# Relational graph layer and scanned feed-forward on eight cores: adjacency loaded by converting GpSimd transfers, with another order of the ramp

## The chip, the cores and the metric

The kernel runs on all 8 cores of one Trainium2 chip. Each core takes 2 of the 16 graphs, and the cores exchange nothing. The time is that of the slowest core, in microseconds (us), from the chip's own clock.

## What is computed

`x` is (16, 512, 128), the adjacency (16, 512, 512) holds an integer relation, and the four relations have one weight matrix each. Cut to what matters:

```python
xn = _layernorm(x)
masks = (relation[None] == rel_ids[:, None, None, None])       # R = 4
h = einsum('rbnm,bmd->rbnd', masks, xn)
x = x + einsum('rbnd,rdo->bno', h, weight) + gnn_bias

h = _layernorm(x)
for _ in range(30):
    h = h + 0.01 * tanh(h)
    h = h * sigmoid(h)                                          # silu
    h = layernorm(h) * ln_w + ln_b
    h = h @ W.T + b
x = x + h
```

## The kernel before

A core has two graphs (batches) b = 0 and 1, each of T = 4 tiles of 128 nodes. The 512 target nodes of a graph are cut in two chunks of 256, so there are C = 4 chunks: 0 and 1 belong to batch 0, 2 and 3 to batch 1. x and the adjacency of a chunk are loaded in two halves (two of the four tiles of source nodes each), the half chunk being one contiguous block of 256 KB in HBM.

The kernel is written by hand, engine by engine: each engine has a list of instructions in a fixed order, and semaphores couple them. It has two parts.

The ramp. SP issues the loads in order: x of batch 0, the adjacency of chunks 0 and 1, x of batch 1, the weights, the constants, the adjacency of chunks 2 and 3 (L221 to L232). ScalarE converts the int32 adjacency into bf16 (`convert`, L391). VectorE takes the statistics of x (L459, L464), GpSimd raises the variance to -1/2 (L254), VectorE normalises (L476) and splits x into two f16 parts, x_hi (L484) and x_lo (L487), and compares the adjacency with 1 to 4, which makes the masks (L496 by halves for chunks 0 and 1, L503 for chunks 2 and 3). TensorE multiplies both parts of x by the masks (L313, 4 relations x 4 tiles x 2 parts = 32 matmuls a chunk), ScalarE copies the sums out (L401), TensorE multiplies them by the four weights (L323). There is one PSUM buffer for each relation, so relation r of the next chunk waits for the copy of relation r of the last. VectorE adds x (`add_x`, L517) and takes statistics, GpSimd makes rstd (L260), VectorE normalises (L527). Beside it TensorE prepares the scaled matrix (`prepare_w2`, L292) and VectorE splits the bias into three bf16 parts (L549 to L559), which SP lays into one tile.

The scan. Each chunk runs through 30 steps of tanh (ScalarE, L412), u (VectorE, L602), silu twice, once straight for the statistics (ScalarE, L417) and once on the transposed u (transpose TensorE L336, ScalarE L422), statistics and scale (VectorE L459, L615), var and rstd (GpSimd L269, L273; var of chunks 0 and 1 on VectorE, L621), product and bias (TensorE L345, L354). The tables `ORDER` fix the order in which each engine serves the four chunks; `DONE` says how many steps of each stage are written out by hand in the ramp before `run_scan` takes over.

Of the kernel before, what the change touches and what calls it, by code (L numbers as in the profile page):

```python
# [5 lines left out]
ALU = mybir.AluOpType  # L6
# [37 lines left out]
DONE = {  # L44
    "tanh": (2, 1, 1, 0), "u": (2, 1, 1, 0), "silu": (1, 1, 1, 0), "stats": (1, 1, 1, 0), "var": (1, 1, 1, 0),
    "rstd": (1, 1, 1, 0), "turn": (1, 1, 0, 0), "silu_T": (1, 1, 0, 0), "product": (1, 1, 0, 0),
    "scale": (1, 1, 0, 0), "bias": (1, 0, 0, 0),
}
# [7 lines left out]
def build(nc, x, adj_t, gnn_weight, columns, rows, out):  # L56
# [18 lines left out]
    with ExitStack() as ctx:  # L75
# [20 lines left out]
        x1 = sb("x1", [P, B, T, D])  # L96
        adj_in = sb("adj_in", [P, C, T, OWN], I32)
        adjT = sb("adjT", [P, C, T, OWN], BF16)
# [66 lines left out]
        s_lo = sem("s_lo")  # L165
        s_conv = sems("s_conv", C)
        s_masks = sems("s_masks", C)
# [43 lines left out]
        @block.sync  # L211
        def _(sp):
            def load_x(b, half):
                own = slice(half * HT, (half + 1) * HT)
                sp.dma_start(x1[:, b, own], x[b, half]).then_inc(s_x[b][half], 16)

            def load_adj(c, half):
                own = slice(half * HT, (half + 1) * HT)
                sp.dma_start(adj_in[:, c, own], adj_t[c, half]).then_inc(s_adj[c][half], 16)

            for half in range(HALVES):  # L221
                load_x(0, half)
            for c in range(CPB):
                for half in range(HALVES):
                    load_adj(c, half)
            for half in range(HALVES):
                load_x(1, half)
            sp.dma_start(wg[:, :, :], gnn_weight).then_inc(s_wg, 16)
            sp.dma_start(consts[:, :], columns).then_inc(s_consts, 16)
            for c in range(CPB, C):  # L230
                for half in range(HALVES):
                    load_adj(c, half)  # L232

            for i in range(3):
                sp.wait_ge(s_split, 2 * i + 1)
                if i == 0:
                    sp.wait_ge(s_ones, 3)
                sp.dma_start(bias3[i:i + 1, :], part[i][:, :]).then_inc(s_bias3, 16)
            for c in LAST_ORDER:
                sp.wait_ge(s_sum[c], 1)  # L240
                sp.dma_start(chunk_of(out, c), chunk_of(x1, c)).then_inc(s_out, 16)
            sp.wait_ge(s_out, 16 * C)

        @block.gpsimd
        def _(pool):
            nc.gpsimd.memset(minus_half[:, :], -0.5).then_inc(s_const, 1)
            pool.wait_ge(s_const, 1)

            def graph_rstd1(b):

                for half in range(HALVES):
                    own = slice(half * HT, (half + 1) * HT)
                    pool.wait_ge(s_var1, b * HALVES + half + 1)
                    nc.gpsimd.tensor_tensor(rstd1[:, b, own], var1[:, b, own], minus_half[:, 0:HT], ALU.pow)\  # L254
                        .then_inc(s_rstd1, 1)
# [24 lines left out]
            step_rstd(1, 0)  # L280
            step_var(2, 0)
            step_rstd(2, 0)
            graph_rstd2(3)
            run_scan("pool", {"var": step_var, "rstd": step_rstd})

        @block.tensor
        def _(pe):
# [39 lines left out]

            pe.wait_ge(s_ones, 3)
            for _ in range(WARM_UP):
                nc.tensor.matmul(warm_ps, ones3[:, :], ones3[:, :].unsqueeze(1).broadcast_to([P, T, P]),  # L330
                                 start=True, stop=True)
            def step_turn(c, step):
# [16 lines left out]
            def step_bias(c, step):  # L349

                pe.wait_ge(s_scaled[c], step + 1)
                if step == 0:
                    pe.wait_ge(s_bias3, 48)
                nc.tensor.matmul(h_ps[c], ones3[:, :], bias3[:, :].unsqueeze(1).broadcast_to([P, TPC, D]),  # L354
                                 start=False, stop=True, skip_group_check=True).then_inc(s_h[c], 1)

            for half in range(HALVES):
                for r in range(R):
                    sum_masks(0, r, [half])
# [8 lines left out]
            for r in range(R):  # L368
                times_weights(1, r)
            step_turn(0, 0)  # L370
            sum_masks(3, 0, range(HALVES))
            for r in range(R):
                times_weights(2, r)
            step_product(0, 0)
            for r in range(1, R):
                sum_masks(3, r, range(HALVES))
            step_turn(1, 0)
            step_bias(0, 0)
            for r in range(R):
                times_weights(3, r)  # L380
            step_product(1, 0)
            run_scan("pe", {"turn": step_turn, "product": step_product, "bias": step_bias})

        @block.scalar
        def _(act):
# [4 lines left out]

            def convert(c):  # L391

                for half in range(HALVES):
                    own = slice(half * HT, (half + 1) * HT)
                    act.wait_ge(s_adj[c][half], 16)
                    nc.scalar.activation(adjT[:, c, own], adj_in[:, c, own], ACT.Identity).then_inc(s_conv[c], 1)  # L396

# [32 lines left out]
            for r in range(R):  # L430
                copy_h(1, r)
            for r in range(R):
# [4 lines left out]
            copy_h(3, 0)  # L437
            step_tanh(1, 0)
            step_silu(1, 0)
            copy_h(3, 1)  # L440
            copy_h(3, 2)
            step_tanh(2, 0)
            copy_h(3, 3)
            step_tanh(0, 1)
            step_silu(2, 0)
            step_silu_T(1, 0)
            run_scan("act", {"tanh": step_tanh, "silu_T": step_silu_T, "silu": step_silu})

        @block.vector
        def _(dve):  # L450
# [29 lines left out]
            def split_x(b, half):  # L480

                own = slice(half * HT, (half + 1) * HT)
                dve.wait_ge(s_xn, b * HALVES + half + 1)
                nc.vector.tensor_scalar(x_hi[:, b, own], xn[:, b, own], SPLIT_SCALE, None, ALU.mult)\  # L484
                    .then_inc(s_hi, 1)
                dve.wait_ge(s_hi, b * HALVES + half + 1)
# [3 lines left out]

            def compare(c, half):

                dve.wait_ge(s_conv[c], half + 1)
                own = slice(half * HT, (half + 1) * HT)
                for r in range(R):
                    nc.vector.tensor_scalar(masks[:, c, r, own], adjT[:, c, own], float(r + 1), None,  # L496
                                            ALU.is_equal).then_inc(s_masks[c], 1)

            def compare_all(c, relations):

                dve.wait_ge(s_conv[c], HALVES)
                for r in relations:
# [169 lines left out]
```

## Time and profile before

| | us |
|---|---|
| median of 3 runs | 172.02 (171.5 to 172.09) |
| profiled execution, its own time | 172.37 |
| its span, slowest core (core 1) | 170.6 |
| spans of all cores | 169.0 to 170.6 |
| busy: VectorE, TensorE, ScalarE, GpSimd | 155.1, 145.9, 132.3, 104.1 |

The span runs from the first to the last instruction of a core; the remaining 1.8 us of the time lie around it. A row of a timeline has the start in us, the busy time in us, engine, line and operation, what is written and read, and in brackets how long the engine had been idle and what ended that. Rows of consecutive equal instructions are merged (x4).

### The profile page before, as it was taken

The page shows a single profiled execution, that of the slowest core. Times are in us where ns is not written, and L with a number is a line of the kernel's source. Part 1 is how long each engine was busy: PE and PEld are TensorE (multiplying, and loading weights), DVE is VectorE, ACT ScalarE, POOL GpSimd, SP SyncE. Part 2 cuts the span into 40 slices and gives each one's busy share as a digit, 9 for nine tenths or more (in the row PEclk, how much of TensorE's full clock was granted, in tenths as well). Part 3 has the DMA queues.
Part 4 walks back from the last instruction along what each step waited for, and adds up shares of the span by engine and source line. Part 5 has one row for each costly group of instructions (what it writes and reads, how often), then busy time and mean ns, then how long its engine had stood idle before and what let it go on. Part 6 is the DMA issues. An engine that isn't in the chain of part 4 may idle for free.

```text
span 170.6 us, 3394 instructions; the slowest of 8 cores (169.0 to 170.6 us)
## 1 busy us (share of the span) xinstructions
PE 145.9 (86%) x1048; PEld 116.8 (68%) x1048; DVE 155.1 (91%) x507; ACT 132.3 (78%) x386; POOL 104.1 (61%) x193
## 2 busy tenths in 40 slices
PE   6799979869888888888888998888888889888881
PEld 2379869757776776777777777777677677777750
DVE  2799976878999999999999999999999999999992
ACT  3458332567899999999999999999999999999960
POOL 1202333445777777777777777777777777777751
PEclk9999999987999999999999999999999999999999
DMA  4991000000000000000000000000000000000002
GB/s 78 284 299 66 2 0 0 4 2 0 0 0 6 2 0 0 0 4 0 2 2 4 0 0 0 0 4 0 2 0 0 6 0 0 0 8 0 0 31 92
DMA packets 2708, 3.82 MB, mean 22 GB/s; under 512 B 385, under 2 KB 1538, under 8 KB 2690
## 3 DMA queue, kind: packets, MB, share of 16 engines
q1 hardware_dynamic: 2688, 3.61, 7.2%
q8 instruction: 8, 0.13, 0.3%
q14 instruction: 10, 0.08, 0.2%
q10 hardware_dynamic: 2, 0.00, 0.0%
HBM read 3.08 MB, written 0.52 MB: 21 GB/s over the span
## 4 chain that ended last, share of the span: by engine, by line
DVE 74%; PE 9%; issue 6%; POOL 3%; DMA 3%; ACT 2%; SPq 0%; POOLq 0%; DVEq 0%
DVE psum L615 28%; DVE stats L459 23%; DVE u L602 16%; PE psum L313 4%; DMA adj_in<-adj_t 3%; PE psum L323 2%; POOL rstd L260 2%; PE psum L345 2%; DVE var L621 1%; POOL rstd L273 1%; PE psum L336 1%; ACT tanh_out L412 1%; DVE h L527 1%; DVE x L510 1%; DVE masks L496 1%
## 5 line engine op out<-in xcount | busy, mean ns | idle before, releaser
L273 POOL TENSOR_TENSOR rstd<-var,minus_half 128x2 f32<-128x2 f32 x120 | 83.8, 698 | 40.3 <-DVE var L621 35.3
L345 PE MATMUL psum<-w,vT 128*128 128x128 f32 x480 | 78.0, 286 | 0.5 <-ACT vT L422 0.5
L345 PEld LDWEIGHTS psum<-w,vT 128*128 128x128 f32 x480 | 63.6, 193 | 5.5 <-ACT vT L422 1.4
L336 PE MATMUL psum<-consts,u 128*128 128x128 f32 x240 | 49.3, 289 | 17.3 <-DVE u L602 17.3
L615 DVE TENSOR_TENSOR psum<-psum,rstd 128x256 f32<-128x256 f32 x120 | 51.5, 429 | 1.1 <-POOL rstd L273 0.8
L459 DVE BATCH_NORM_STATS2 stats<-v 128x6 f32<-128x256 f32 x120 | 50.9, 424 | 1.3 <-ACT v L417 1.3
L422 ACT ACTIVATE vT<-psum 128x256 f32<-128x256 f32 x120 | 45.9, 383 | 7.6 <-PE psum L336 1.7
L417 ACT ACTIVATE v<-u 128x256 f32<-128x256 f32 x120 | 49.6, 413 | 2.5 <-DVE u L602 2.5
L412 ACT ACTIVATE tanh_out<-psum 128x256 f32<-128x256 f32 x116 | 44.2, 381 | 6.8 <-PE psum L354 6.0
L336 PEld LDWEIGHTS psum<-consts,u 128*128 128x128 f32 x240 | 27.5, 143 | 30.5 <-DVE u L602 30.0
L602 DVE SCALAR_TENSOR_TENSOR u<-tanh_out,psum 128x256 f32<-128x256 f32 x116 | 47.2, 407 | 0.3
L354 PE MATMUL psum<-bias,ones 128*128 128x256 bf16 x120 | 33.7, 281 | 1.5 <-DVE psum L615 1.5
L354 PEld LDWEIGHTS psum<-bias,ones 128*128 128x128 bf16 x120 | 11.8, 98 | 6.6 <-DVE psum L615 2.5
L269 POOL TENSOR_SCALAR var<-stats 128x2 f32<-128x2 f32 x60 | 13.0, 217 | 3.1 <-DVE stats L459 3.0
L313 PE MATMUL psum<-masks,x_hi 128*128 128x256 f16 x64 | 12.2, 273 | 1.3 <-DVE masks L496 1.3
L313 PE MATMUL psum<-masks,x_lo 128*128 128x256 f16 x64 | 12.2, 273 | 0.0
L621 DVE TENSOR_SCALAR var<-stats 128x2 f32<-128x2 f32 x60 | 10.2, 169 | 2.1
L260 POOL TENSOR_TENSOR rstd<-var,minus_half 128x2 f32<-128x2 f32 x4 | 4.6, 1160 | 8.6 <-DVE var L464 8.6
L401 ACT ACTIVATE hT<-psum 128x256 f32<-128x256 f32 x16 | 5.6, 380 | 5.1 <-PE psum L313 5.0
L254 POOL TENSOR_TENSOR rstd<-var,minus_half 128x2 f32<-128x2 f32 x4 | 2.7, 695 | 10.4 <-DVE var L464 10.4
L396 ACT ACTIVATE adjT<-adj_in 128x512 bf16<-128x512 int32 x8 | 5.0, 630 | 5.0 <-DMA adj_in<-adj_t 4.7
L313 PEld LDWEIGHTS psum<-masks,x_hi 128*128 128x128 f16 x64 | 6.0, 98 | 3.3 <-DVE masks L496 2.5
(41 smaller groups left out, 61.3 us busy)
## 6 DMA issues: line engine op xcount, KB each, us to landing
adj_in<-adj_t SPq DMA_DIRECT2D x8, 256.0 KB, 6.3
x<-x SPq DMA_DIRECT2D x4, 128.0 KB, 5.4
out<-x SPq DMA_DIRECT2D x4, 128.0 KB, 1.9
wg<-gnn_weight SPq DMA_DIRECT2D x1, 256.0 KB, 6.8
consts<-columns SPq DMA_DIRECT2D x1, 193.0 KB, 6.5
bias<-part SPq DMA_DIRECT2D x3, 0.2 KB, 1.6
ffn_bias<-rows ACTq DMA_DIRECT2D x1, 0.5 KB
```

The lines of the kernel that those rows point to most:

```text
L269: nc.gpsimd.tensor_scalar(var[:, c], stats[:, c, :, 2], D * EPS, None, ALU.add).then_inc(s_var[c], 1)
L273: nc.gpsimd.tensor_tensor(rstd[:, c], var[:, c], minus_half[:, 0:TPC], ALU.pow)\
L313: last = nc.tensor.matmul(hT_ps[r], part_of_x[:, b, i, :], masks[:, c, r, i, :], start=(i == 0 and part_of_x is x_hi), stop=(i == T - 1 an ...
L336: last = nc.tensor.transpose(uT_ps[c][:, t, :], u[:, c, t, :], ident)
L345: last = nc.tensor.matmul(h_ps[c][:, t, :], vT[:, c, t, :], w2[:, :], start=(t == 0), stop=(t == TPC - 1))
L354: nc.tensor.matmul(h_ps[c], ones3[:, :], bias3[:, :].unsqueeze(1).broadcast_to([P, TPC, D]), start=False, stop=True, skip_group_check=True ...
L412: nc.scalar.activation(tanh_out[:, c], src, ACT.Tanh).then_inc(s_tanh[c], 1)
L417: nc.scalar.activation(v[:, c], u[:, c], ACT.Silu).then_inc(s_v[c], 1)
L422: nc.scalar.activation(vT[:, c], uT_ps[c], ACT.Silu).then_inc(s_vT[c], 1)
L459: return nc.vector.bn_stats(st.rearrange("p t s -> p (t s)"), src.rearrange("p t d -> p d t"))
L602: nc.vector.scalar_tensor_tensor(out=u[:, c], in0=tanh_out[:, c], scalar=TANH_SHARE, in1=h0[:, c] if step == 0 else h_ps[c], op0=ALU.mult, ...
L615: nc.vector.tensor_tensor(h_ps[c], h_ps[c], over_features(rstd[:, c]), ALU.mult)\
```

## The change

- The int32 tile `adj_in` and the eight conversions by ScalarE go. GpSimd's queue issues the eight loads of half chunks itself, from int32 in HBM into the bf16 tile `adjT`: two ahead of everything, one after each of the two pows of batch 0 (`load_adj(1, 0)` between them), and the four of chunks 2 and 3 ahead of the pows of batch 1. The compares wait for the transfers.
- SP issues x of both batches first, then the weights and constants.
- x_hi of batch 0 is made by ScalarE (`high_part`), that of batch 1 stays on VectorE.
- VectorE normalises the second half of x after two of the four compares of the first half. All compares of chunk 3 come after `normalise_h(0)`, in place of being spread between the small steps of the bias split. `add_gnn_bias`, `add_x` and `step_scale(0, 0)` change places.
- TensorE: the first transpose comes after the weights of chunk 2, the first product between the weights of chunk 3, the transpose of chunk 2 is written out by hand, the bias of chunk 0 comes after it, and six warm-up matmuls of 512 columns (`keep_clock(6)`) stand ahead of the scan.
- `DONE` follows from that: tanh and u of chunk 0 step 1 and others are left to `run_scan`. The tables `ORDER` are as before.

```diff
             def load_x(b, half):
...
-            for half in range(HALVES):
-                load_x(0, half)
-            for c in range(CPB):
+            for b in range(B):
                 for half in range(HALVES):
-                    load_adj(c, half)
-            for half in range(HALVES):
-                load_x(1, half)
+                    load_x(b, half)
             sp.dma_start(wg[:, :, :], gnn_weight).then_inc(s_wg, 16)
             sp.dma_start(consts[:, :], columns).then_inc(s_consts, 16)
-            for c in range(CPB, C):
-                for half in range(HALVES):
-                    load_adj(c, half)
...
+            def load_adj(c, half):
+
+                own = slice(half * HT, (half + 1) * HT)
+                pool.dma_start(adjT[:, c, own], adj_t[c, half]).then_inc(s_adj[c][half], 16)
...
-            for b in range(B):
-                graph_rstd1(b)
+            load_adj(0, 0)
+            load_adj(0, 1)
+            graph_rstd1(0, 0)
+            load_adj(1, 0)
+            graph_rstd1(0, 1)
+            load_adj(1, 1)
+            for c in range(CPB, C):
+                for half in range(HALVES):
+                    load_adj(c, half)
+            for half in range(HALVES):
+                graph_rstd1(1, half)
...
             graph_rstd2(0)
+            graph_rstd2(1)
             step_rstd(0, 0)
-            graph_rstd2(1)
             graph_rstd2(2)
             step_rstd(1, 0)
+            graph_rstd2(3)
             step_var(2, 0)
             step_rstd(2, 0)
-            graph_rstd2(3)
...
+            def keep_clock(count):
+
+                for _ in range(count):
+                    nc.tensor.matmul(warm_ps, ones3[:, :], ones3[:, :].unsqueeze(1).broadcast_to([P, T, P]),
+                                     start=True, stop=True)
...
             for r in range(R):
                 times_weights(1, r)
-            step_turn(0, 0)
             sum_masks(3, 0, range(HALVES))
             for r in range(R):
                 times_weights(2, r)
-            step_product(0, 0)
+            step_turn(0, 0)
             for r in range(1, R):
                 sum_masks(3, r, range(HALVES))
+            times_weights(3, 0)
+            times_weights(3, 1)
+            step_product(0, 0)
+            times_weights(3, 2)
+            times_weights(3, 3)
             step_turn(1, 0)
+            step_turn(2, 0)
             step_bias(0, 0)
-            for r in range(R):
-                times_weights(3, r)
             step_product(1, 0)
+            keep_clock(6)
...
-            def convert(c):
...
+            def high_part(half):
+
+                own = slice(half * HT, (half + 1) * HT)
+                act.wait_ge(s_xn, half + 1)
+                nc.scalar.activation(x_hi[:, 0, own], xn[:, 0, own], ACT.Identity,
+                                     scale=SPLIT_SCALE).then_inc(s_hi, 1)
...
-            convert(0)
-            convert(1)
+            high_part(0)
+            high_part(1)
             for r in range(R):
                 copy_h(0, r)
-            convert(2)
-            convert(3)
...
             normalise_x(0, 0)
             stats_of_x(0, 1)
             split_x(0, 0)
-            compare(0, 0)
+            compare(0, 0, [0, 1])
             normalise_x(0, 1)
+            compare(0, 0, [2, 3])
             split_x(0, 1)
             compare(0, 1)
...
             compare_all(2, range(R))
+            add_gnn_bias(0)
             finish_w()
-            add_gnn_bias(0)
+            add_x(0)
             split_bias(0)
-            add_x(0)
             split_bias(1)
-            compare_all(3, [0])
             next_part(1)
-            compare_all(3, [1])
             split_bias(2)
-            compare_all(3, [2])
             next_part(2)
-            compare_all(3, [3])
             normalise_h(0)
-            add_gnn_bias(1)
-
+            compare_all(3, range(R))
...
             step_u(0, 0)
+            add_x(1)
             step_stats(0, 0)
             step_var(0, 0)
-            add_x(1)
+            add_gnn_bias(1)
             normalise_h(1)
-            step_scale(0, 0)
             add_x(2)
             step_u(1, 0)
+            normalise_h(2)
             step_stats(1, 0)
             step_var(1, 0)
-            normalise_h(2)
             step_u(2, 0)
-            step_u(0, 1)
+            step_scale(0, 0)
+            add_x(3)
             step_stats(2, 0)
-            add_x(3)
-            step_scale(1, 0)
             normalise_h(3)
```

## Rows read from the trace of the kernel before

**Rows 1.** The page of core 1: totals of VectorE, and the chain by engine.

```profile
PE 145.9 (86%) x1048; PEld 116.8 (68%) x1048; DVE 155.1 (91%) x507; ACT 132.3 (78%) x386; POOL 104.1 (61%) x193
...
DVE 74%; PE 9%; issue 6%; POOL 3%; DMA 3%; ACT 2%; SPq 0%; POOLq 0%; DVEq 0%
```

**Rows 2.** The view of all cores: span in us, mean granted TensorE clock.

```profile
core 1: 170.6 us, clock 0.989
...
core 7: 170.1 us, clock 0.989
```

**Rows 3.** Core 7 by stretches: length, busy us (instructions) by engine, clock, DMA share, GB/s.

```profile
5.00:10.00 5.00, 4.48 (x31) 2.83 (x30) 4.68 (x21) 2.52 (x5) 0.69 (x1) 1.00 1.01 249
10.00:20.00 10.00, 9.65 (x86) 8.43 (x85) 8.84 (x33) 5.64 (x15) 1.79 (x3) 1.00 0.34 118
20.00:30.00 10.00, 8.88 (x81) 8.26 (x80) 7.33 (x25) 3.68 (x10) 4.21 (x4) 1.00 0.00 0
30.00:37.00 7.00, 5.26 (x39) 4.26 (x38) 5.35 (x18) 3.85 (x12) 2.92 (x5) 0.98 0.01 4
37.00:41.00 4.00, 4.00 (x22) 3.36 (x21) 3.23 (x10) 2.62 (x9) 2.60 (x6) 0.61 0.00 0
...
45.00:170.10 125.10, 106.83 (x769) 85.92 (x769) 119.88 (x386) 108.59 (x326) 88.45 (x165) 1.00 0.02 6
```

**Rows 4.** Timeline of TensorE on core 7: mask matmuls (L313), weights (L323), transpose (L336).

```profile
6.73 0.39 PE L313 MATMUL psum<-masks,x_hi 128*128 128x256 f16 x2 [0.34 <-DVE masks L496]
...
8.84 0.39 PE L313 MATMUL psum<-masks,x_hi 128*128 128x256 f16 x2 [0.19 <-DVE masks L496]
...
14.09 1.95 PE L323 MATMUL psum<-wg,hT 128*128 128x128 f32 x16
...
20.60 1.95 PE L323 MATMUL psum<-wg,hT 128*128 128x128 f32 x16
23.67 0.44 PE L336 MATMUL psum<-consts,u 128*128 128x128 f32 x2 [1.12 <-DVE u L602]
24.82 1.95 PE L323 MATMUL psum<-wg,hT 128*128 128x128 f32 x16
...
30.00 2.12 PE L323 MATMUL psum<-wg,hT 128*128 128x128 f32 x16
```

**Rows 5.** Timeline of ScalarE on core 7: the first of eight conversions.

```profile
5.72 0.63 ACT L396 ACTIVATE adjT<-adj_in 128x512 bf16<-128x512 int32 x1 [2.99 <-DMA adj_in<-adj_t]
```

**Rows 6.** Timeline of VectorE on core 7.

```profile
5.45 0.28 DVE L484 TENSOR_SCALAR x_hi<-xn 128x256 f16<-128x256 f32 x1
...
6.38 0.90 DVE L496 TENSOR_SCALAR masks<-adjT 128x512 f16<-128x512 bf16 x4 [0.18 <-ACT adjT L396]
7.20 0.59 DVE L476 TENSOR_SCALAR xn<-x,st,rstd 128x128 f32<-128x128 f32 x2
...
14.96 1.42 DVE L503 TENSOR_SCALAR masks<-adjT 128x1024 f16<-128x1024 bf16 x4
...
21.08 0.41 DVE L503 TENSOR_SCALAR masks<-adjT 128x1024 f16<-128x1024 bf16 x1
...
35.33 0.42 DVE L602 SCALAR_TENSOR_TENSOR u<-tanh_out,h 128x256 f32<-128x256 f32 x1 [0.48 <-ACT tanh_out L412]
```

**Rows 7.** Costliest groups on the page: busy us, mean ns of one, idle before.

```profile
L401 ACT ACTIVATE hT<-psum 128x256 f32<-128x256 f32 x16 | 5.6, 380 | 5.1 <-PE psum L313 5.0
```

**Rows 8.** Timeline of TensorE on core 1: the twelve warm-up matmuls.

```profile
1.33 5.24 PE L330 MATMUL psum<-ones 128*128 128x512 bf16 x12 [1.33 <-DVE ones L455]
```

**Rows 9.** The tile x on core 1: its issues, and the time from issue to landing.

```profile
L215 SPq DMA_DIRECT2D x<-x x4: 380/424/526, 0.7 to 4.0; - x4
...
DMA to landing us min/median/max: 2.3/5.4/6.0
```

**Rows 10.** Timeline of GpSimd on core 7: first pow of x, first pow of h.

```profile
3.68 0.69 POOL L254 TENSOR_TENSOR rstd<-var,minus_half 128x2 f32<-128x2 f32 x1 [2.86 <-DVE var L464]
...
19.57 2.47 POOL L260 TENSOR_TENSOR rstd<-var,minus_half 128x2 f32<-128x2 f32 x1 [6.58 <-DVE var L464]
```

More of the change, by code:

```diff
@@ L44 @@
 DONE = {
-    "tanh": (2, 1, 1, 0), "u": (2, 1, 1, 0), "silu": (1, 1, 1, 0), "stats": (1, 1, 1, 0), "var": (1, 1, 1, 0),
-    "rstd": (1, 1, 1, 0), "turn": (1, 1, 0, 0), "silu_T": (1, 1, 0, 0), "product": (1, 1, 0, 0),
-    "scale": (1, 1, 0, 0), "bias": (1, 0, 0, 0),
+    "tanh": (1, 1, 1, 0), "u": (1, 1, 1, 0), "silu": (1, 1, 1, 0), "stats": (1, 1, 1, 0), "var": (1, 1, 1, 0),
+    "rstd": (1, 1, 1, 0), "turn": (1, 1, 1, 0), "silu_T": (1, 0, 0, 0), "product": (1, 1, 0, 0),
+    "scale": (1, 0, 0, 0), "bias": (1, 0, 0, 0),
 }
@@ L96, in build @@
         x1 = sb("x1", [P, B, T, D])
-        adj_in = sb("adj_in", [P, C, T, OWN], I32)
         adjT = sb("adjT", [P, C, T, OWN], BF16)
@@ L165, in build @@
         s_lo = sem("s_lo")
-        s_conv = sems("s_conv", C)
         s_masks = sems("s_masks", C)
@@ L215, in load_x @@
                 sp.dma_start(x1[:, b, own], x[b, half]).then_inc(s_x[b][half], 16)
-            def load_adj(c, half):
-                own = slice(half * HT, (half + 1) * HT)
-                sp.dma_start(adj_in[:, c, own], adj_t[c, half]).then_inc(s_adj[c][half], 16)
-            for half in range(HALVES):
-                load_x(0, half)
-            for c in range(CPB):
+            for b in range(B):
                 for half in range(HALVES):
-                    load_adj(c, half)
-            for half in range(HALVES):
-                load_x(1, half)
+                    load_x(b, half)
             sp.dma_start(wg[:, :, :], gnn_weight).then_inc(s_wg, 16)
             sp.dma_start(consts[:, :], columns).then_inc(s_consts, 16)
-            for c in range(CPB, C):
-                for half in range(HALVES):
-                    load_adj(c, half)
             for i in range(3):
@@ L247, in _, with graph_rstd1 @@
             pool.wait_ge(s_const, 1)
[L249 to L255, printed above, removed]
+            def load_adj(c, half):
+                own = slice(half * HT, (half + 1) * HT)
+                pool.dma_start(adjT[:, c, own], adj_t[c, half]).then_inc(s_adj[c][half], 16)
+            def graph_rstd1(b, half):
+                own = slice(half * HT, (half + 1) * HT)
+                pool.wait_ge(s_var1, b * HALVES + half + 1)
+                nc.gpsimd.tensor_tensor(rstd1[:, b, own], var1[:, b, own], minus_half[:, 0:HT], ALU.pow)\
+                    .then_inc(s_rstd1, 1)
             def graph_rstd2(c):
@@ L326, in times_weights @@
                     last.then_inc(s_y, 1)
[L328 to L331, printed above, removed]
+            def keep_clock(count):
+                for _ in range(count):
+                    nc.tensor.matmul(warm_ps, ones3[:, :], ones3[:, :].unsqueeze(1).broadcast_to([P, T, P]),
+                                     start=True, stop=True)
             def step_turn(c, step):
@@ L355, in step_bias @@
                                  start=False, stop=True, skip_group_check=True).then_inc(s_h[c], 1)
+            pe.wait_ge(s_ones, 3)
+            keep_clock(WARM_UP)
             for half in range(HALVES):
@@ L389, in _ @@
             nc.scalar.activation(warm[:, :], warm[:, :], ACT.Silu).then_inc(s_warm, 1)
-            def convert(c):
[L393 to L396, printed above, removed]
+            def high_part(half):
+                own = slice(half * HT, (half + 1) * HT)
+                act.wait_ge(s_xn, half + 1)
+                nc.scalar.activation(x_hi[:, 0, own], xn[:, 0, own], ACT.Identity,
+                                     scale=SPLIT_SCALE).then_inc(s_hi, 1)
             def copy_h(c, r):
@@ L422, in step_silu_T @@
                 nc.scalar.activation(vT[:, c], uT_ps[c], ACT.Silu).then_inc(s_vT[c], 1)
-            convert(0)
-            convert(1)
+            high_part(0)
+            high_part(1)
             for r in range(R):
                 copy_h(0, r)
-            convert(2)
-            convert(3)
-            for r in range(R):
-                copy_h(1, r)
+            copy_h(1, 0)
+            copy_h(1, 1)
+            copy_h(1, 2)
+            copy_h(1, 3)
             for r in range(R):
@@ L438, in _ @@
             step_tanh(1, 0)
+            copy_h(3, 1)
             step_silu(1, 0)
-            copy_h(3, 1)
             copy_h(3, 2)
@@ L443, in _ @@
             copy_h(3, 3)
-            step_tanh(0, 1)
             step_silu(2, 0)
-            step_silu_T(1, 0)
             run_scan("act", {"tanh": step_tanh, "silu_T": step_silu_T, "silu": step_silu})
@@ L482, in split_x @@
                 own = slice(half * HT, (half + 1) * HT)
-                dve.wait_ge(s_xn, b * HALVES + half + 1)
-                nc.vector.tensor_scalar(x_hi[:, b, own], xn[:, b, own], SPLIT_SCALE, None, ALU.mult)\
-                    .then_inc(s_hi, 1)
+                if b > 0:
+                    dve.wait_ge(s_xn, b * HALVES + half + 1)
+                    nc.vector.tensor_scalar(x_hi[:, b, own], xn[:, b, own], SPLIT_SCALE, None, ALU.mult)\
+                        .then_inc(s_hi, 1)
                 dve.wait_ge(s_hi, b * HALVES + half + 1)
@@ L489, in split_x, with compare @@
                     .then_inc(s_lo, 1)
-            def compare(c, half):
-                dve.wait_ge(s_conv[c], half + 1)
+            def compare(c, half, relations=range(R)):
+                dve.wait_ge(s_adj[c][half], 16)
                 own = slice(half * HT, (half + 1) * HT)
-                for r in range(R):
+                for r in relations:
                     nc.vector.tensor_scalar(masks[:, c, r, own], adjT[:, c, own], float(r + 1), None,
@@ L499, in compare_all @@
             def compare_all(c, relations):
-                dve.wait_ge(s_conv[c], HALVES)
+                for half in range(HALVES):
+                    dve.wait_ge(s_adj[c][half], 16)
                 for r in relations:
```

## The prediction, made blind

> **What bounds the kernel now.** I read the engine totals and the chain that ended last first [rows 1]. VectorE is busy 91% of the span and holds 74% of the chain, so the end moves only when VectorE gets less to do or stands idle for less. Then the spans of the cores [rows 2]: the slowest is core 1 with 170.6 us; core 7 (170.1) has an undisturbed ramp, so I walk through that one. Its table by stages [rows 3] shows where VectorE is idle. From 45 us on it is busy 119.88 of 125.10, by a fixed order that the change leaves alone apart from how it is entered. Before 5 us it waits for the first x. Between 5 and 41 us it is idle 0.32 + 1.16 + 2.67 + 1.65 + 0.77 = 6.6 us. The ramp change can win out of these 6.6 us, plus any work it takes off VectorE. What holds VectorE there is TensorE: it gets its first mask at 6.73, its second half at 8.84, and works nearly without a break to 22.4 (20.60 and 1.8 of weights, [rows 4]). So two things set the ramp's end: when TensorE starts, and what it stops for.
>
> **Conversions and x_hi.** The eight conversions cost ScalarE 0.63 us each [rows 5], but only those of the first chunk lie on the path: the first compare on core 7 waited 0.18 us for one [rows 6]. All others lie beside TensorE's and VectorE's work, so taking them away is worth about nothing by itself. x_hi of batch 0 goes from VectorE (0.28 us at 5.45, about 0.33 from start to start, [rows 6]) to ScalarE, where an operation of 256 columns takes 0.38 [rows 7]. The first lies under the statistics of the second half of x, which VectorE does until 5.45, so x_lo can start at about 5.5 and the first compare at 5.9, against 6.38. The second x_hi stands behind the remaining half of the compares. First compare of the second half: 5.9 + 0.82 (four compares, 7.20 less 6.38) + 0.63 (normalise) + 0.35 + some handing over = 7.8 to 7.9; TensorE needs some 0.3 from there and starts its second half at 8.1, against 8.84 [rows 4].
>
> **TensorE walked forward if nothing else is late.** 48 mask matmuls took 8.84 to 14.09, 0.109 each; the weights of a chunk 1.8 [rows 4].
> - From 8.1: 48 matmuls to 13.4, weights of chunk 0 to 15.2, w2 to 15.8. Before, 17.1 (20.60 less 32 x 0.109): there 1.2 lay between the weights' end at 15.9 and chunk 2, twice what w2 itself takes, because ScalarE's copies of chunk 1 stood behind the conversions of chunks 2 and 3. Gained 1.3.
> - Chunk 2: 32 x 0.109 to 19.3, weights of chunk 1 to 21.1, against 22.4. Its masks need VectorE, which compares chunk 2 in 1.42 [rows 6] and, as x of batch 1 is not later than before, is done by 16.4.
> - Chunk 3, relation 0: before, TensorE stood 1.12 for the u of the first transpose [rows 4]. Now the transpose comes after the weights of chunk 2. The masks of chunk 3 are compared only after normalise_h(0); add_x(0) at 17.2 to 18.1, five small bias steps, the rstd on GpSimd (0.69 alone, [rows 10]) and the normalisation put the first of them at about 20.3, ahead of TensorE's 21.1. Sum of chunk 3 relation 0 to 22.0, weights of chunk 2 to 23.8, against 26.6 (24.82 + 1.8). Gained 2.8.
> - Transpose 0.3, three relations 2.6, weights of chunk 3 and one product 2.2: 28.9, against 32.1 (30.00 + 2.12, [rows 4]). Gained 3.2.
> From there the order add_x(3), statistics, rstd, normalise, tanh, u is unchanged and took 3.2 us before (u of chunk 3 at 35.33, [rows 6]), so it lands at 32.1. The extra transposes by hand, and add_gnn_bias and add_x moved on VectorE, fill stretches in which VectorE was idle (2.67 of 10 us between 20 and 30): priced at nothing under that cover, and each up to its own 0.4 to 0.7 us without it.
>
> **keep_clock(6).** Between 37 and 41 us the granted clock was 0.61 on core 7, about half of the time at the lower level of 1.2 GHz, after TensorE had been idle 1.7 us between 30 and 37; VectorE was idle 0.77 there [rows 3]. The 12 warm-up matmuls took 5.24 us at the lower level, 0.44 each [rows 8]; six cost 1.3 us at the full clock and 2.6 at the lower one. They are queued ahead of the transpose of chunk 0 step 1, and product 2 and bias 1 are behind that. u of that step is ready at about 30.5 and the matmuls end at 31.4, so up to 0.9 is lost and up to 0.8 of idle time is won back. Between +0.9 and -0.8; I take -0.2. The sum so far is 3.4 us gained.
>
> **The GpSimd queue.** No row shows a transfer issued by GpSimd. Two transfers go out between 0.8 and 3.68, when GpSimd was idle: nothing lost, if each takes under 1.4. Below that sit 0.42 (an issue by SP, [rows 9]) and 0.69 (a pow on GpSimd, [rows 10]); above it 2.47. That last is the row that matters: the rstd at 19.57 took 2.47 instead of 0.69 while VectorE ran its compares, and ended 0.55 after the last of them (21.08 + 0.41, [rows 6]). GpSimd was locked out for the whole run of compares. The third transfer falls beside normalise_x(0), the fourth beside the compares of chunk 0, and the fifth to eighth stand ahead of the rstd of batch 1, which normalise_x(1) awaits. I take 0.7 to 1.0 for each while VectorE leaves room, and a lockout of about 1 us in total on the path, between 0 (walk above) and 2.5 (next part), nearer to the lower because VectorE, once it starves, stands idle and lets GpSimd through. The Trainium skill, SBUF — State Buffer, Summary: rules for kernel authors, speaks against the change by the same road: descriptors of a GpSimd-issued DMA can't be written while VectorE runs a two-port mode. By that rule the rival "locked out" below is the case. The Trainium skill, DMA: Bandwidth & Descriptors, Specifications, names about 1 us to the first byte on this queue against 0.6 on SP's, which would put the first half chunk 0.4 later; no row shows it.
>
> The transfers still read 256 KB each from HBM, while the DMA engines are at a share of 1.01 between 5 and 10 us [rows 3], so the arrivals should not be faster than before. x now shares turns with the adjacency instead of running ahead of it; x and the first half chunk together are the same bytes, so I leave the first landing where it was (5.72, the conversion's start on core 7, [rows 5]), just under the 5.9 of the walk. Later than that counts one to one.
>
> **Sum.** 3.4 gained, 1.0 given back: 2.4. The profiled execution took 172.37 (span 170.6 and 1.8 around it), so 170.0; the median of the runs is 0.35 lower than the profiled one, so 169.6.
>
> **Rivals.**
> 1. Nothing late (walk as it stands): 172.0 - 3.4 = 168.6. For it: the idle time [rows 3]; against it: the 2.47 [rows 10]. Chance 0.15.
> 2. Locked out. The fourth transfer (adjacency of chunk 1, second half) is handed to GpSimd at about 6.4, when the compares have begun. It gets through only when VectorE stops at 9.5 because that half is missing: 0.7 to issue, some 2.3 to land (the quickest x, [rows 9]), so VectorE resumes at 12.5, and chunk 1 leaves TensorE at 15.9 rather than 13.4. That gives back 2.5 of 3.4: 171.1. For it: the lockout row; against it: short gaps between compares, x_lo and statistics. Chance 0.22.
> 3. Slower: the five issues ahead of the rstd of batch 1. If each costs d on GpSimd, that rstd starts at 6.4 + 5d; x of batch 1 and the first mask of chunk 2 are 3.5 later (rstd 0.7, two halves 2.4, compare 0.4), and TensorE wants it at 15.8. Up to d = 1.2 it is hidden; from d = 1.9 on it costs more than the 3.4 gained; at 2.47 it costs 6.4, and the kernel takes 175.0. The same loss comes if the converting transfers land over 2.2 us apart. For it: 2.47 was seen; against it: while VectorE waits, nothing locks GpSimd out. Chance 0.21.
> My forecast (partly locked out) has 0.42.
>
> **Chances.** 0.5% is about what a measurement of this kernel can tell from no change, 0.86 us here. Faster by more: all of the forecast and of rival 1, and a fifth of rival 2: 0.61. Slower by more: nearly all of rival 3 and a bit of 2: 0.22. Within: 0.17. The range goes from 168.0 (rival 1 and a better clock stretch) to 173.5, in rival 3 at d = 2.1; beyond lies about 0.1 above and 0.07 below.
>
> **What would show it.** Right: first compare at 5.9 to 6.3; TensorE without a gap from the first half to w2; the last weights of chunk 3 ending near 30; u of chunk 3 at 32 to 33.5; GpSimd's issues of 0.7 to 1.0 us, some stretched beside compares. Wrong: compares waiting for a DMA over 1 us, normalise_x(1) waiting for rstd (rival 3), a longer step in the scan (busy share after 45 us not the same), or the clock low again near 35 us.

## The result, and the profile after

| | before | after |
|---|---|---|
| median | 171.83 us (171.5 to 172.09, 5 runs) | 170.13 us (169.77 to 170.62, 5 runs) |
| profiled execution, its own time | 172.37 | 169.77 |
| slowest span | 170.6 (core 1) | 168.0 (core 7) |
| u of chunk 3 enters the scan, core 7 | 35.33 | 34.11 |

The ratio is 0.9903 (95%: 0.9879 to 0.9927): 1.7 us faster, clear of noise. The forecast was 169.6.

The page of the changed kernel (core 7): totals, chain, DMA queues, and the issues of GpSimd.

```profile
span 168.0 us, 3399 instructions; the slowest of 8 cores (167.2 to 168.0 us)
PE 144.6 (86%) x1054; PEld 115.5 (69%) x1054; DVE 154.2 (92%) x505; ACT 128.8 (77%) x380; POOL 107.6 (64%) x201
...
q0 software_dynamic: 1152, 1.05, 5.0%
q1 hardware_dynamic: 1536, 1.51, 3.0%
...
DVE 74%; PE 11%; issue 6%; DMA 5%; POOL 2%; POOLq 0%; DVEq 0%
...
adjT<-adj_t POOLq DMA_DIRECT2D x8, 128.0 KB, 6.6
```

VectorE still carries 74% of the chain, as in [rows 1]; the DMA share of the chain rose to 5%. q0 is GpSimd's queue; 128 KB is what a transfer writes, it reads 256 KB.

The same stretches of core 7 as in [rows 3] (length, busy us by engine, clock, DMA share, GB/s written):

```profile
5.00:10.00 5.00, 3.53 (x29) 2.44 (x28) 3.62 (x14) 1.16 (x3) 3.76 (x6) 1.00 1.04 198
10.00:20.00 10.00, 9.22 (x82) 7.74 (x80) 8.75 (x31) 3.38 (x9) 1.38 (x2) 1.00 0.42 60
20.00:30.00 10.00, 10.00 (x93) 9.52 (x92) 8.74 (x30) 4.59 (x14) 3.68 (x5) 1.00 0.01 2
30.00:37.00 7.00, 6.39 (x46) 4.68 (x45) 5.83 (x18) 4.21 (x14) 3.44 (x7) 1.00 0.00 0
37.00:41.00 4.00, 3.64 (x28) 2.91 (x26) 3.93 (x14) 3.64 (x12) 2.97 (x6) 1.00 0.01 2
```

VectorE's idle time per stretch went from 0.32, 1.16, 2.67, 1.65, 0.77 to 1.38, 1.25, 1.26, 1.17, 0.07: 6.57 to 5.13 us in all. The gain lies after 20 us (2.59), and 1.15 of it is given back before, nearly all between 5 and 10. The clock is 1.00 between 37 and 41 (0.61 before).

Where the head lost it, on VectorE of core 7 (answers to [rows 6]):

```profile
6.71 0.51 DVE L502 TENSOR_SCALAR masks<-adjT 128x512 f16<-128x512 bf16 x2 [0.90 <-DMA adjT<-adj_t]
...
10.66 0.90 DVE L502 TENSOR_SCALAR masks<-adjT 128x512 f16<-128x512 bf16 x4 [1.04 <-DMA adjT<-adj_t]
11.90 0.90 DVE L502 TENSOR_SCALAR masks<-adjT 128x512 f16<-128x512 bf16 x4 [0.34 <-DMA adjT<-adj_t]
...
34.11 0.41 DVE L605 SCALAR_TENSOR_TENSOR u<-tanh_out,h 128x256 f32<-128x256 f32 x1
```

Three waits of together 2.3 us, all for the arrival of the adjacency (on the other cores 1.1 to 1.9). TensorE of the same core (answers to [rows 4]):

```profile
8.96 0.39 PE L312 MATMUL psum<-masks,x_hi 128*128 128x256 f16 x2
...
12.25 0.39 PE L312 MATMUL psum<-masks,x_hi 128*128 128x256 f16 x2 [0.60 <-DVE masks L502]
...
15.32 1.95 PE L322 MATMUL psum<-wg,hT 128*128 128x128 f32 x16
...
21.24 1.95 PE L322 MATMUL psum<-wg,hT 128*128 128x128 f32 x16
...
23.90 1.95 PE L322 MATMUL psum<-wg,hT 128*128 128x128 f32 x16
25.69 0.38 PE L337 MATMUL psum<-consts,u 128*128 128x128 f32 x2
...
29.86 1.06 PE L322 MATMUL psum<-wg,hT 128*128 128x128 f32 x8
```

Up to 21.24 it is 0.64 later than before (20.60), then the stop of 1.12 for the transpose is gone and the last weights end at 30.9 instead of 32.1. And GpSimd (answers to [rows 10]), with its operations on the tile (duration in ns, minimum, median, maximum):

```profile
1.26 1.29 POOL L238 DMA_DIRECT2D adjT<-adj_t  x2 [0.43 <-POOL minus_half L232]
...
6.36 2.95 POOL L238 DMA_DIRECT2D adjT<-adj_t  x5
...
20.28 0.69 POOL L250 TENSOR_TENSOR rstd<-var,minus_half 128x2 f32<-128x2 f32 x1 [5.46 <-DVE var L469]
```

```profile
L502 DVE TENSOR_SCALAR masks<-adjT x16: 273/284/409, 6.7 to 12.5; 128x512 f16<-128x512 bf16 x16
L238 POOL DMA_DIRECT2D adjT<-adj_t x8: 535/566/807, 1.3 to 8.8; - x8
```

An issue costs 0.57 us, and five of them took 2.95 beside VectorE's normalising and three short runs of compares: 0.59 each, on no core over 0.92. The pow that had taken 2.47 takes 0.69, and no compare runs beside it any more. In the kernel before, that pow stood on the way to the transpose for which TensorE stopped; VectorE there:

```profile
22.08 0.60 DVE L527 TENSOR_SCALAR h<-x,st,rstd 128x128 f32<-128x128 f32 x2 [0.59 <-POOL rstd L260]
```

So up to 0.59 of the stop of 1.12 was this rstd.

### The profile page after: what moved, and what is told of

It reads as the page before. It is cut to its first block, busy times and chain, and to the rows that moved or that the text cites. A ratio compares the mean times of both kernels' runs of the same rounds, so it can differ in the third digit from the quotient of the medians.

```text
span 168.0 us, 3399 instructions; the slowest of 8 cores (167.2 to 168.0 us)
## 1 busy us (share of the span) xinstructions
PE 144.6 (86%) x1054; PEld 115.5 (69%) x1054; DVE 154.2 (92%) x505; ACT 128.8 (77%) x380; POOL 107.6 (64%) x201
## 3 DMA queue, kind: packets, MB, share of 16 engines
q0 software_dynamic: 1152, 1.05, 5.0%
## 4 chain that ended last, share of the span: by engine, by line
DVE 74%; PE 11%; issue 6%; DMA 5%; POOL 2%; POOLq 0%; DVEq 0%
DVE psum L618 30%; DVE stats L464 24%; DVE u L605 16%; PE psum L312 6%; PE psum L322 4%; DMA adjT<-adj_t 3%; DVE var L624 1%; DMA x<-x 1%; POOL rstd L244 1%; POOL rstd L272 1%; DVE st L464 1%; POOLq L75 0%; POOL rstd L250 0%; DVE xn L481 0%; DVE var L469 0%
## 5 line engine op out<-in xcount | busy, mean ns | idle before, releaser
L272 POOL TENSOR_TENSOR rstd<-var,minus_half 128x2 f32<-128x2 f32 x120 | 84.2, 702 | 36.6 <-DVE var L624 31.6
L346 PE MATMUL psum<-w,vT 128*128 128x128 f32 x480 | 77.1, 283 | 0.1
L346 PEld LDWEIGHTS psum<-w,vT 128*128 128x128 f32 x480 | 62.8, 191 | 5.1 <-ACT vT L429 0.6
L408 ACT ACTIVATE hT<-psum 128x256 f32<-128x256 f32 x16 | 6.1, 381 | 9.0 <-PE psum L312 8.9
L250 POOL TENSOR_TENSOR rstd<-var,minus_half 128x2 f32<-128x2 f32 x4 | 2.9, 715 | 12.2 <-DVE var L469 12.2
L322 PE MATMUL psum<-wg,hT 128*128 128x128 f32 x64 | 8.0, 275 | 0.0
L322 PEld LDWEIGHTS psum<-wg,hT 128*128 128x128 f32 x64 | 7.5, 192 | 0.0
```

The costliest lines, as they stand in the source:

```text
L322: last = nc.tensor.matmul(y_ps[c][:, t, :], hT[:, c, r, t * P:(t + 1) * P], wg[:, r, :], start=(r == 0 and t == 0), stop=(r == R - 1 and t ...
L346: last = nc.tensor.matmul(h_ps[c][:, t, :], vT[:, c, t, :], w2[:, :], start=(t == 0), stop=(t == TPC - 1))
```

## The experiments

My theory after this look: the new order gains, the warm-up matmuls keep the clock, and the transfers give some of it back because they arrive late, not because GpSimd is locked out. Ratios are to the kernel before on the same chip, and small differences between times of different chips say nothing.

**The order alone.** The new order, its six warm-up matmuls included, with the loads, ScalarE's conversions and x_hi of before (the cut is against the changed kernel).

```diff
-                pool.dma_start(adjT[:, c, own], adj_t[c, half]).then_inc(s_adj[c][half], 16)
+                sp.dma_start(adj_in[:, c, own], adj_t[c, half]).then_inc(s_adj[c][half], 16)
...
-            high_part(0)
-            high_part(1)
+            convert(0)
+            convert(1)
             for r in range(R):
                 copy_h(0, r)
+            convert(2)
+            convert(3)
```

> The new order of TensorE, VectorE, ScalarE and the scan's entry with keep_clock, but loads, conversions by ScalarE and x_hi on VectorE as before. My theory: the order is worth 1.5 us in the ramp and 0.9 by the clock, and the converting transfers give back some 0.6 of it, so this is a bit faster than the whole change: 169.4 (ratio 0.986), chunk 2 leaving for TensorE near 17.1 instead of 17.7. Rival (the transfers are themselves a part of the gain, because ScalarE's copies no longer wait behind conversions): about 170.7, slower than the whole change.

Measured: 169.79 us, ratio 0.988 (0.9856 to 0.9904). Run again beside the changed kernel on one chip:

> The reorder alone (loads and ScalarE's conversions as before) again, beside the whole change on one chip. If the transfers give back time it is faster than the whole change again, by about 0.2 to 0.3% (ratio 0.986 to 0.989); if the difference of the first time was the chip's, the two come out alike.

> The changed kernel itself, unaltered, so that it stands on the same chip as the three others: ratio to before 0.988 to 0.992.

Measured: the order alone 0.9877 (0.9838 to 0.9915), the change 0.989 (0.985 to 0.9929). The order with its six matmuls carries the whole gain; its other parts weren't tried one by one. Twice it came out ahead of the change, by 0.2 and 0.1%, but the intervals overlap: whether the transfers cost anything within the new order isn't settled. TensorE of core 7 with the order alone:

```profile
16.45 0.46 PE L291 MATMUL psum<-wT_scaled,centre 128*128 128x128 f32 x2 [0.37 <-ACT hT L408]
20.65 1.95 PE L322 MATMUL psum<-wg,hT 128*128 128x128 f32 x16
```

The chunk 1 weights begin at 20.65 as before (20.60), 0.6 earlier than with the transfers. The stop of 0.37 for ScalarE's copies stays here; the transfers remove it, so part of what the arrivals cost comes back there.

**The transfers alone**, with the order of before from the masks of batch 0 on and without the extra warm-up matmuls (the cut is against the kernel before).

```diff
-                sp.dma_start(adj_in[:, c, own], adj_t[c, half]).then_inc(s_adj[c][half], 16)
...
+                pool.dma_start(adjT[:, c, own], adj_t[c, half]).then_inc(s_adj[c][half], 16)
...
-            convert(0)
-            convert(1)
+            high_part(0)
+            high_part(1)
             for r in range(R):
                 copy_h(0, r)
-            convert(2)
-            convert(3)
```

> Only the converting transfers, x_hi of batch 0 on ScalarE and the split of the first compares; everything from the masks of batch 0 on in the order of before, no keep_clock. My theory: compares wait for arrivals as in the whole change, so TensorE begins chunk 2 about 0.6 later than before and the time is 172.4 (ratio 1.003). Rival (the transfers win by themselves): below 171.4.

Measured: 172.85 us, ratio 1.0057 (1.0039 to 1.0075), slower by 1.0 us. By themselves the transfers don't win. The cost forecast was 0.6. Why they cost 1.0 in this order, and only 0.1 to 0.2% between the medians within the new one, isn't shown.

**No warm-up ahead of the scan.**

```diff
             step_product(1, 0)
-            keep_clock(6)
```

> The whole change without the six warm-up matmuls ahead of the scan. If they are what keeps the clock at 1.00 between 37 and 41 us, the granted clock there falls again towards 0.6 and the time rises by 0.5 to 0.9 us, to 170.8. Rival (the tighter order alone keeps TensorE busy enough, and the matmuls only stand in the way): clock stays at 1.00, time 169.8 to 170.1.

Measured: 171.37 us, ratio 0.9959 (0.9932 to 0.9986), 0.6% above the change. The twelve executions spread from 169.67 to 172.2: in the one of 169.67 every core had a mean clock of 0.992 or more, in the other eleven (170.75 and up) at least one core had 0.987 or less. Core 0 of this run, two stretches (all engines) and then TensorE's timeline:

```profile
33.00:37.00 4.00, 2.41 (x14) 2.15 (x13) 3.21 (x12) 1.98 (x7) 2.28 (x4) 0.76 0.00 0
37.00:41.00 4.00, 3.73 (x24) 2.93 (x24) 3.36 (x11) 2.97 (x10) 2.33 (x5) 0.82 0.01 2
```

```profile
34.86 0.55 PE L337 MATMUL psum<-consts,u 128*128 128x128 f32 x2 [1.59 <-DVE u L604]
35.20 1.06 PE L346 MATMUL psum<-w,vT 128*128 128x128 f32 x4
```

TensorE idles 1.59 us ahead of the scan, then four product matmuls take 1.06 instead of 0.61 (2.4 GHz down to 1.2). Not every core falls: all eight idled 1.6 us there, and in this execution cores 0 and 2 fell. Core 0 needed 135.0 us from u of chunk 3 (35.05) to its end (170.1); core 7 kept 1.00 and needed 133.8 (33.92 to 167.7), against 133.9 in the change. Core 2, the other one that fell, needed 134.7. So the matmuls cost nothing where the clock would have held, and where it wouldn't they save 0.9 to 1.2 us, on whichever core sets the time. Over 33 to 41 us, cores 0, 1 and 7 of the kernel before stood at 0.79; in all eleven profiled executions with the six matmuls, of whatever version, all eight cores stood at 1.00. Without the six a core falls in some executions and not in others: the transfers alone, profiled once, had all eight at 1.00 too, after idle times of 1.27 to 1.29 as before. The six matmuls on the order of before weren't tried.

**Four transfers ahead.** Both chunks of batch 0 issued ahead of the first rstd.

```diff
             load_adj(0, 0)
             load_adj(0, 1)
-            graph_rstd1(0, 0)
             load_adj(1, 0)
-            graph_rstd1(0, 1)
             load_adj(1, 1)
+            graph_rstd1(0, 0)
+            graph_rstd1(0, 1)
```

> The four transfers of batch 0 are all issued ahead of the first rstd; at 0.57 us each they end at 3.4 before that rstd is due at 3.56. Theory A (arrivals are late because they were issued late and behind GpSimd's other work): the compares of chunk 1 wait 1.4 us less, time 169.0. Theory B (the DMA engines are full from 4 to 12 us and the other queue takes turns, so an earlier issue changes little): wait of the chunk 1 compares shortened by under 0.5, time 169.8 to 170.1; the first half chunk may even land later.

Measured: 170.88 us, ratio 0.9933 (0.9902 to 0.9964). GpSimd and VectorE of core 7:

```profile
1.26 2.35 POOL L238 DMA_DIRECT2D adjT<-adj_t  x4 [0.43 <-POOL minus_half L232]
```

```profile
10.41 0.90 DVE L502 TENSOR_SCALAR masks<-adjT 128x512 f16<-128x512 bf16 x4 [0.97 <-DMA adjT<-adj_t]
11.77 0.90 DVE L502 TENSOR_SCALAR masks<-adjT 128x512 f16<-128x512 bf16 x4 [0.46 <-DMA adjT<-adj_t]
```

All four are out at 3.6, the last 3 us sooner than in the change, and chunk 1 still arrives within 0.3 us of where it did. With SP's loads in flight, late issue, and with it any lockout of these issues, is not what the compares wait for. The time is above both forecasts (0.3% above the change, intervals overlapping): on cores 1, 2 and 6 the first compare waited 1.1 to 1.5 for its transfer and began at 7.4 to 7.8. In the change the latest of the eight cores began at 6.97 in one profile and at 7.68 in the other, so whether the four issues ahead do this isn't shown.

**SP's other loads held back** until chunk 0 has landed.

```diff
+            sp.wait_ge(s_adj[0][1], 16)
             for half in range(HALVES):
                 load_x(1, half)
```

> The whole change, but SP holds x of batch 1, the weights and the constants back until the second half chunk of chunk 0 has landed. Theory A (the arrivals are late because the SP queue's other 0.7 MB take turns with the adjacency): the first compare starts by 6.0, chunk 1's compares wait under 0.5 us, the last chunk 1 matmul ends near 14, time 169.0 to 169.4. Theory B (the converting transfers themselves are slower on the DMA engines): the waits shrink by less than half, time 169.8 or more; x of batch 1 may then be what VectorE waits for near 12.

Measured: 174.56 us, ratio 1.0087 (1.0053 to 1.0122). VectorE of core 7:

```profile
5.63 0.49 DVE L504 TENSOR_SCALAR masks<-adjT 128x512 f16<-128x512 bf16 x2
...
10.04 0.90 DVE L504 TENSOR_SCALAR masks<-adjT 128x512 f16<-128x512 bf16 x4 [0.28 <-DMA adjT<-adj_t]
...
15.19 0.23 DVE L543 TENSOR_SCALAR centre<-consts 128x128 f32<-128x128 f32 x1 [3.18 <-DMA consts<-columns]
```

The same for core 1:

```profile
11.70 0.90 DVE L504 TENSOR_SCALAR masks<-adjT 128x512 f16<-128x512 bf16 x4 [1.50 <-DMA adjT<-adj_t]
```

Half of theory A is there: without x of batch 1, weights and constants in turn, no core waits for chunk 0 or for the first half of chunk 1, and the first compare starts at 5.63 to 6.46. But the last half of chunk 1, issued at 6.3 to 7.1 while SP's held loads go out, is later than in the change on most cores: core 7's wait of 0.28 is the exception, the seven others wait 1.50 to 3.54. The constants come late on all eight (0.31 to 3.18), so the result is slower and the forecast of the time was wrong. With both edits together:

> Both: the four transfers of batch 0 issued ahead of the first rstd, and SP's other loads held back until chunk 0 has landed. Under theory A the compares of batch 0 never wait over 0.3 us and the time is 168.8 to 169.2, the best of all with converting transfers. Under theory B no better than holding back alone.

Measured: 174.11 us, ratio 1.0053 (1.0027 to 1.008). No compare of batch 0 waits for a transfer on any core, so with SP's loads held the early issue does count. It is still slower than before: VectorE now waits for what was held back, on core 7 1.53 us for x of batch 1 and 1.70 for the constants.

**The same queue without the conversion.** ScalarE converts again; its conversions of chunks 2 and 3 and the waits on them are left out of the cut.

```diff
-                pool.dma_start(adjT[:, c, own], adj_t[c, half]).then_inc(s_adj[c][half], 16)
+                pool.dma_start(adj_in[:, c, own], adj_t[c, half]).then_inc(s_adj[c][half], 16)
...
             high_part(0)
+            convert(0, 0)
             high_part(1)
+            convert(0, 1)
+            convert(1, 0)
+            convert(1, 1)
```

> The whole change, with the same eight transfers from GpSimd's queue at the same places, but without the conversion (int32 into int32) and ScalarE converting as before. If the converting makes the transfers slow, arrivals at ScalarE are earlier by 1 us or more and x_hi aside the time is that of the reorder alone, 169.8 or better. If it is the queue and the turns (theory A), the arrivals are as in the whole change and 0.63 of conversion comes on top: 170.5 to 170.9.

Measured: 171.55 us, ratio 0.9917 (0.9889 to 0.9945). GpSimd's queue on the page of core 7, and ScalarE there:

```profile
q0 software_dynamic: 640, 2.10, 4.2%
```

```profile
6.87 0.63 ACT L411 ACTIVATE adjT<-adj_in 128x512 bf16<-128x512 int32 x1 [0.95 <-DMA adj_in<-adj_t]
...
11.77 1.19 ACT L411 ACTIVATE adjT<-adj_in 128x512 bf16<-128x512 int32 x2 [2.14 <-DMA adj_in<-adj_t]
```

int32 lands no earlier: 6.87 and 11.77, against 6.71 and 10.66 with the conversion. So the lateness doesn't come from converting; what remains is the queue and its turns. Converting is not free, though: 1152 packets for 640, and on core 7 5.0% of 168.0 = 8.4 us of all 16 engines against 4.2% of 169.5 = 7.1. The shares differ by core (4.6 to 5.4% against 4.1 to 4.7%); in the mean of all eight it is 8.4 against 7.4 us, 13% more for the same bytes read. The time itself is between the two forecasts, within 0.2% of the change in ratio.

**By need.** SP waits for the first half chunk only, and chunk 3 is issued after the rstd of batch 1.

```diff
+            sp.wait_ge(s_adj[0][0], 16)
...
-            for c in range(CPB, C):
-                for half in range(HALVES):
-                    load_adj(c, half)
+            for half in range(HALVES):
+                load_adj(CPB, half)
             for half in range(HALVES):
                 graph_rstd1(1, half)
+            for half in range(HALVES):
+                load_adj(CPB + 1, half)
```

> The whole change with the transfers in the order in which they are needed: SP holds x of batch 1, weights and constants only until the first half chunk has landed, and GpSimd issues chunk 3 after the rstd of batch 1. If turns on full DMA engines are what the change gave back, the waits of batch 0's compares (2.3 us in all on core 7) fall to under 1 us without the constants being late, and the ratio is 0.984 to 0.987. If the engines have no room at all by 12 us, the wait only moves to the constants or x of batch 1: 0.990 or worse.

Measured: 174.27 us, ratio 1.0126 (1.0077 to 1.0175). The opposite of what I expected; VectorE of core 7 (all eight cores waited, 1.7 to 5.0):

```profile
14.01 0.90 DVE L505 TENSOR_SCALAR masks<-adjT 128x512 f16<-128x512 bf16 x4 [4.00 <-DMA adjT<-adj_t]
```

The second half of chunk 1 is 2.1 us later than in the change, although less stood in the queues. It is the half that was late on seven cores with SP held, and the one that was on time on all eight when it was issued by 3.6 as well: both times that it is late, it is issued about when SP's held loads go out. That fits turns with them, but the DMA share of core 7 from 8 to 12 us is only 0.74 to 0.77, so "full engines" doesn't explain it. Why this half is so late stays open.

**A hybrid.** Chunks 0 and 1 by SP and ScalarE, chunks 2 and 3 by converting transfers, on the new order (the cut is against the order alone).

```diff
             for half in range(HALVES):
                 graph_rstd1(0, half)
+            pool.wait_ge(s_adj[CPB - 1][HALVES - 1], 16)
+            for c in range(CPB, C):
+                for half in range(HALVES):
+                    own = slice(half * HT, (half + 1) * HT)
+                    pool.dma_start(adjT[:, c, own], adj_t[c, half]).then_inc(s_adj[c][half], 16)
```

> The reorder with chunks 0 and 1 loaded by SP as int32 and converted by ScalarE, chunks 2 and 3 by converting transfers that GpSimd issues once chunk 1 has landed. TensorE's stop of 0.37 us for ScalarE's copies (behind the conversions of chunks 2 and 3) goes, so 0.4 faster than the reorder alone: 169.4. Rival: four issues on GpSimd hold back the rstd of batch 1 or arrive after VectorE wants chunk 2 near 15 us, and the time is 170.0 or more.

Measured: 170.38 us beside a kernel before of 173.1 on that chip, ratio 0.9846 (0.9811 to 0.988). GpSimd of core 7 (the first issue, then all four merged) and VectorE:

```profile
8.96 2.25 POOL L264 DMA_DIRECT2D adjT<-adj_t  x1 [2.16 <-DMA adj_in<-adj_t]
```

```profile
8.96 3.86 POOL L264 DMA_DIRECT2D adjT<-adj_t  x4 [2.16 <-DMA adj_in<-adj_t]
```

```profile
8.58 2.51 DVE L504 TENSOR_SCALAR masks<-adjT 128x512 f16<-128x512 bf16 x12
...
13.59 0.60 DVE L484 TENSOR_SCALAR xn<-x,st,rstd 128x128 f32<-128x128 f32 x2 [1.10 <-POOL rstd L249]
```

Here the lockout exists, and it hits one issue: the first took 2.25 us and ended 0.12 after the last of twelve compares in a row (8.58 + 2.51), the three behind it 0.54 each. On six of the eight cores one issue took 1.7 to 2.3 us so, on cores 0 and 2 none over 0.82. VectorE waits 1.10 for the rstd behind them. It costs little, as TensorE works on. By ratio the forecast (0.4 under the order alone) fits better than its rival, but the intervals overlap. Then, with chunk 3 behind the rstd, x_hi of the second half on ScalarE and the first compares split:

```diff
-            for c in range(CPB, C):
-                for half in range(HALVES):
+            load_converted(CPB)
             for half in range(HALVES):
                 graph_rstd1(1, half)
+            load_converted(CPB + 1)
```

> The hybrid (chunks 0 and 1 by SP and ScalarE, chunks 2 and 3 converting) with chunk 3 issued after the rstd of batch 1, so that VectorE does not wait 1.1 us for it, and x_hi of the second half on ScalarE. Both lie partly under TensorE, which worked without a break there: 0.3 us faster than the hybrid at most, ratio 0.982 to 0.985.

Measured: 169.53 us beside 172.28, ratio 0.9836 (0.9795 to 0.9876). Its median lies 0.85 us under that of the change and 0.64 under the order alone on the same chip: the fastest version of this study. The intervals of the ratios still touch, but all six of its executions (169.24 to 169.7) lie below all six of either other (169.82 and up).

## Why the prediction came out as it did

- **The number and the signs.** The time came within 0.5 us of the forecast, but most of what the prediction named as signs of being right did not come: the first compare at 6.71 (5.9 to 6.3), TensorE with gaps before w2 (none), the last weights ending at 30.9 (near 30), u of chunk 3 at 34.11 (32 to 33.5), issues of 0.57 (0.7 to 1.0). A sign of being wrong did come: a compare that waited 1.04 for a DMA. The close number is in part luck, as the sum below shows.
- **The first compare** was forecast at 5.9 and came at 6.71. The step that failed is "I leave the first landing where it was": x_lo was ready, but the half chunk landed 0.8 later (0.90 of wait). In the three runs that held SP back (alone, with four ahead, by need) no core waited over 0.17 for that half, which speaks for turns with SP's queue.
- **TensorE's walk.** Second half 8.96 (forecast without lateness 8.1), weights of chunk 0 at 15.32 (13.4), of chunk 1 done at 23.0 (21.1), of chunk 2 at 25.7 (23.8), the last at 30.9 (28.9). From 15.3 on the walk is right to 0.1 us; all of the 1.9 to 2.0 arose before, in the arrivals. What the new order itself wins went as computed: at the last weights 3.2 was forecast, and 1.2 was measured behind arrivals that cost 2.0.
- **The GpSimd term** was 1.0 of lockout. The size was half of what was given back, and in this kernel the mechanism was another: the issues took 0.57, five beside the compares 2.95, some 0.1 us more than five undisturbed ones. What I took for the row that matters, the 2.47, did not come back in the change; the hybrid shows that it could have, with one issue of 2.25 beside twelve compares in a row, where the change has at most four in a row beside its issues. The rival "locked out", 171.1, wasn't the case. The Trainium skill, SBUF — State Buffer, Summary: rules for kernel authors, says that descriptor generation for such transfers is starved while VectorE is in its 2x or 4x mode; the hybrid's 2.25 agrees, and the change's 0.59 an issue doesn't. What fits the runs is the Trainium skill, DMA: Bandwidth & Descriptors, Issuing engines are not separate DMA queues: transfers from all issuing engines run on the same 16 DMA engines and interleave. The late half of "by need" is not explained by it alone. I had written that x and the adjacency share turns, and priced it at nothing.
- **keep_clock** was -0.2 and is worth about 1.0 (0.6% of 170): the term is mis-sized by five. I charged it up to 0.9 for standing in the way, and it costs nothing there, since TensorE waits for u anyway (0.29 of idle remained behind the six, which took 1.46). I also misread the row: a mean of 0.61 between the levels 1.00 and 0.50 is about 0.8 of the 4 us at 1.2 GHz, not half.
- **The sum** on core 7: 3.2 by the order, less 2.0 by the arrivals, is the 1.22 seen at u of chunk 3 (35.33 to 34.11); 0.9 more comes after it, with the clock (134.8 against 133.9 to the end). Together 2.1 on this core. Forecast 2.4, measured 1.7 between the medians: two misses of opposite sign, 1.0 too little for what is given back and 0.7 too little for the clock (on core 7), nearly cancel. That is luck.
- **Rival 3** (issues above 1.9 us each) was far off: 0.57. Its other half, transfers that land late and cost more than the order gains, is the direction in which "held back" and "by need" went.

## What to carry to other kernels

A load moved to another queue has to be priced at its arrival among everything else in flight, not at its issue: here eight transfers, cheap to issue, came late, and delaying their neighbours only moved the wait. When a change bundles an order and a mechanism, run each alone; here the order, with six warm-up matmuls in it, carried the gain and the mechanism alone was 0.6% slower. Look at every core before a wait is called gone: one core of eight showed 0.28 where the others showed 1.5 to 3.5. A few matmuls that keep TensorE going over a gap of 1.6 us ahead of a long loop were worth 0.6%, because a single core that drops its clock sets the time.

## What the runs showed of the hardware that I had not expected

- An issue by GpSimd of 128 rows of 2 KB took 0.54 to 0.92 us in the change, not much above an issue by SP (0.42). Beside twelve compares in a row one issue took up to 2.25.
- A converting transfer makes 1152 packets for the 640 of the plain one and takes 13% more of the engines' time in the mean of the cores (18% on core 7).
- The clock fell on some cores and not on others of the same execution, after the same idle time of 1.59 us (cores 0 and 2 of the run without warm-up: 0.76 and 0.72 from 33 to 37 us; core 7: 1.00 to 41 us).
